# Output projection: transposes half a tile later, first norm ahead of the preceding tile's second, last tile in halves

### What does this kernel compute?

```python
x = x + _layernorm(attention(_layernorm(x)))      # attention ends: out @ w_out.T + b_out
x = x + _layernorm(ffn(_layernorm(x)))            # ffn: spline weights, silu(gate) * up, down
# _layernorm: (x - mean) / sqrt(var + 1e-5) over the 2048 columns
```

### Which lines change?

On VectorE the four evictions of tile `to` and its mean and scale now stand in front of the statistics of tile `to - 1`'s sum. ScalarE's order becomes: first norm of `to`, copies of the transposes of `to - 2`, second norm of `to - 1`. TensorE transposes tile `to - 2` behind column block 1 of tile `to`. For the last tile the first norm, the addition and the second norm are made in halves of 1024 columns, and VectorE adds the upper half.

```diff
@@ sync
                     for to in range(8):
                         y.wait_ge(add_x, to + 1)
+                        if to == 7:
+                            y.wait_ge(add_v, 1)
@@ tensor
                         for hc in range(16):
+                            if to == 7 and hc == 8:
+                                t.wait_ge(norm_b, 9)
...
                             mm.then_inc(o_mm, 1)
-                        if to >= 1:
-                            transposes(to - 1)
+                            if to >= 2 and j == 1:
+                                transposes(to - 2)
+                    transposes(6)
                     transposes(7)
@@ vector
                     def second(to, b):
-                        v.wait_ge(add_x, to + 1)
-                        for j in range(4):
+                        if to < 7:
+                            v.wait_ge(add_x, to + 1)
+                        else:
+                            v.wait_ge(dx_ld[to % 3], 16 * (to // 3 + 1))
+                            v.wait_ge(norm_a, 9)
+                            v.tensor_tensor(xt[to % 3][:, 1024:2048], xt[to % 3][:, 1024:2048],
+                                            yt[to % 2][:, 1024:2048], ALU.add).then_inc(add_v, 1)
+                            v.wait_ge(add_v, 1)
+                        for j in ((0, 1, 2, 3) if to < 7 else (2, 3, 0, 1)):
+                            if to == 7 and j == 0:
+                                v.wait_ge(add_x, to + 1)
                             v.bn_stats(st[2 + to % 2][:, 6 * j:6 * j + 6],
                                        xt[to % 3][:, j * 512:j * 512 + 512]).then_inc(stat, 1)
-                        mean_and_scale(mv[2 + to % 2], st[2 + to % 2], b, 2 * to + 2)
+                        mean_and_scale(mv[2 + to % 2], st[2 + to % 2], b, 2 * to + 3 if to < 7 else 16)
...
                     for to in range(8):
-                        first(to, 0)
-                        first(to, 1)
+                        for q in range(4):
+                            first(to, q)
+                        mean_and_scale(mv[to % 2], st[to % 2], max(14 * to - 7, 0), max(2 * to, 1))
                         if to >= 1:
-                            second(to - 1, 14 * to - 5)
-                        first(to, 2)
-                        first(to, 3)
-                        mean_and_scale(mv[to % 2], st[to % 2], 14 * to, 2 * to + 1)
-                    second(7, 14 * 8 - 7)
+                            second(to - 1, 14 * to)
+                    second(7, 105)
@@ scalar
-                        s.activation(xn[to % 2][:, :], xt[to % 3][:, :], AF.Identity, bias=m[:, 4:5],
-                                     scale=m[:, 3:4]).then_inc(norm_b, 1)
+                        for c, w in ((0, 2048),) if to < 7 else ((0, 1024), (1024, 1024)):
+                            s.activation(xn[to % 2][:, c:c + w], xt[to % 3][:, c:c + w], AF.Identity,
+                                         bias=m[:, 4:5], scale=m[:, 3:4]).then_inc(norm_b, 1)

                     for to in range(8):
-                        if to >= 1:
-                            second(to - 1, 14 * to - 5)
+                        m = mv[to % 2]
+                        deviation(m, max(14 * to - 7, 0))
+                        for c, w in ((0, 2048),) if to < 7 else ((0, 1024), (1024, 1024)):
+                            s.activation(yt[to % 2][:, c:c + w], yt[to % 2][:, c:c + w], AF.Identity,
+                                         bias=m[:, 4:5], scale=m[:, 3:4]).then_inc(norm_a, 1)
                         if to >= 2:
                             store_features(to - 2)
-                        m = mv[to % 2]
-                        deviation(m, 14 * to)
-                        s.activation(yt[to % 2][:, :], yt[to % 2][:, :], AF.Identity, bias=m[:, 4:5],
-                                     scale=m[:, 3:4]).then_inc(norm_a, 1)
-                    second(7, 14 * 8 - 7)
+                        if to >= 1:
+                            second(to - 1, 14 * to)
                     store_features(6)
+                    second(7, 105)
                     store_features(7)
@@ gpsimd
-                        p.tensor_add(xt[to % 3][:, :], xt[to % 3][:, :], yt[to % 2][:, :]).then_inc(add_x, 1)
+                        w = 2048 if to < 7 else 1024
+                        p.tensor_add(xt[to % 3][:, 0:w], xt[to % 3][:, 0:w], yt[to % 2][:, 0:w]).then_inc(add_x, 1)
```

More of the change, by code:

```diff
@@ L921, in build_program @@
                 "bo_ld", "o_mm", "o_ev", "statD", "devD", "norm_a", "add_x", "norm_b", "tr_mmD", "tr_evD")
+            (add_v,) = sems("add_v")
             with nc.Block() as blk:
```

### Where does the old version spend its time?

One profiled execution on the slowest core, in us unless ns is written; L12 is line 12 of the kernel. 1 busy time (PEld: TensorE's weight loads), 2 busy tenths in 40 slices (PEclk: granted clock), 3 DMA queues, 4 the chain that ended last, 5 costly groups with the idle time before them and its releaser, 6 DMA issues. The chain is left out here.

```text
span 1490.9 us, 22037 instructions; the slowest of 8 cores (1477.8 to 1490.9 us)
## 1 busy us (share of the span) xinstructions
PE 1244.0 (83%) x6928; PEld 611.7 (41%) x6928; DVE 628.6 (42%) x1065; ACT 559.5 (38%) x744; POOL 229.1 (15%) x230
## 2 busy tenths in 40 slices
PE   1799999999999999996675598857989865999961
PEld 1454555455555555553343344422333322443431
DVE  1662333333333333342332345543878843222436
ACT  1664333333333333332222223334767742221222
POOL 0001000010001100011100013220434520211332
PEclk9999999999999999998987799988999987999985
DMA  8745455484655744379849363322789766657484
GB/s 184 219 167 79 82 87 89 72 128 69 78 87 100 118 74 74 70 121 110 101 71 143 67 199 113 135 91 60 219 263 281 226 211 225 228 170 252 143 285 168
DMA packets 227977, 210.91 MB, mean 141 GB/s; under 512 B 159740, under 2 KB 194172, under 8 KB 221212
## 3 DMA queue, kind: packets, MB, share of 16 engines
q1 hardware_dynamic: 202508, 153.91, 39.5%
q0 software_dynamic: 25360, 55.59, 19.9%
HBM read 166.46 MB, written 38.80 MB: 138 GB/s over the span
## 5 line engine op out<-in xcount | busy, mean ns | idle before, releaser
L588 PE MATMUL pq<-x2T,wqk 128*128 128x512 bf16 x1536 | 363.1, 385 | 0.0
L859 ACT ACTIVATE probs<-pscore,nmax 128x256 bf16<-128x256 f32 (+7 forms) x128 | 156.2, 1220 | 296.3 <-DVE nmax L881 243.0
L881 DVE TENSOR_REDUCE nmax<-pscore 128x1 f32<-128x256 f32 (+7 forms) x128 | 173.6, 1357 | 195.6 <-PE pscore L803 195.6
L588 PE MATMUL pq<-wvsb,x2T 128*128 128x512 bf16 x1024 | 240.3, 382 | 0.0
L588 PEld LDWEIGHTS pq<-x2T,wqk 128*128 128x128 bf16 x1536 | 149.5, 99 | 158.4 <-issue 9.0
L588 PEld LDWEIGHTS pq<-wvsb,x2T 128*128 128x128 bf16 x1024 | 98.8, 99 | 105.6 <-issue 3.5
L887 DVE RECIPROCAL rsum<-pout 128x1 f32<-128x1 f32 x128 | 21.6, 169 | 257.4 <-PE pout L816 257.4
L816 PE MATMUL pout<-vb,probsT 128*128 128x129 bf16 x1152 | 91.3, 228 | 43.4 <-DMA probsT<-probs 41.5
L816 PEld LDWEIGHTS pout<-vb,probsT 128*128 128x128 bf16 x1152 | 79.8, 102 | 74.8 <-issue 47.0
L801 PE MATMUL pscore<-kT,qT 128*128 128x512 bf16 (+1 forms) x320 | 84.0, 361 | 26.8 <-ACT probs L859 11.8
L1763 DVE TENSOR_TENSOR gact<-gsil,pu 128x512 bf16<-128x512 bf16 x136 | 91.2, 683 | 25.2 <-ACT gsil L1631 8.1
(11 more groups left out here) (145 smaller groups left out, 1453.2 us busy)
## 6 DMA issues: line engine op xcount, KB each, us to landing
xt<-x_row SPq DMA_DIRECT2D x16, 1024.0 KB, 5.6
wqk<-wqk POOLq DMA_DIRECT2D x56, 256.0 KB, 4.5
act<-act_d SPq DMA_DIRECT2D x32, 384.0 KB, 7.4
dtr<-d_tr SPq DMA_DIRECT2D x16, 608.0 KB
xtD<-x_row SPq DMA_DIRECT2D x8, 1024.0 KB, 8.0
xmid<-xtD SPq DMA_DIRECT2D x8, 1024.0 KB, 4.6
gtp<-g_tp SPq DMA_DIRECT2D x34, 240.0 KB
wvsb<-wv POOLq DMA_DIRECT2D x24, 256.0 KB, 4.8
```

The lines of the kernel that those rows point to most:

```text
L588: mm = t.matmul(pq[n % 2][:, :], lhs, rhs, start=(hc == 0), stop=(hc == 15))
L859: s.activation(P[n % 2][:, 0:w], ps[:, 0:w], AF.Exp, bias=nm[:, n % 2:n % 2 + 1], scale=1.0).then_inc(p_ev, 1)
L881: v.tensor_reduce(nm[:, n % 2:n % 2 + 1], ps[:, 0:w], op=ALU.max, axis=AX.X, negate=True).then_inc(mx_ev, 1)
```

### What were the times without the change?

| | |
|---|---|
| time, median of 3 runs | 1491.98 us (1491.47 to 1494.8) |
| profiled execution | 1492.48 us |
| its span, slowest core (7) | 1490.9 us |
| spans of the cores | 1477.8 to 1490.9 us |
| granted TensorE clock, mean of a core | 0.938 to 0.946 |
| TensorE busy | 1244.0 us (83% of the span) |
| VectorE / ScalarE / GpSimd busy | 628.6 / 559.5 / 229.1 us |
| projection matmuls (L973) on core 7 | 855.2 to 990.3 us of the span |
| last copy of this stage (L1027) ends | 1010.8 us |

### What happened to the run time?

The edit hardly moved the run time (+0.47%).

| | before | after |
|---|---|---|
| time, median of 8 runs | 1493.97 us (1491.47 to 1495.84) | 1500.36 us (1495.63 to 1507.21) |
| ratio to before | | 1.0047, 95% interval 1.0028 to 1.0066 |
| profiled execution | 1492.48 us | 1498.79 us |
| span of the slowest core | 1490.9 us (core 7) | 1497.2 us (core 3) |
| tile 1's first matmul to tile 7's last, mean of the cores | 118.9 us | 126.3 us |

The kernel became slower by 0.47%, some 7 us. The last two lines of the table are worked out from each core's timeline; together the stage grew by 6.0 us, which accounts for nearly all of it.

A forecast was written before the change was run, and what follows sets the result against it. The stage was taken as bound by TensorE and what stops it at the transposes. Five periods (+12.5 us), a shorter first period (0.8) and tail (about 1.8) gave about +9.9, intact clock +4; predicted 1500.5 us, range 1495.2 to 1503.8.

The forecast's parts named there:

- the forecast's own sum of 9.9 us: Whole stage: five periods of +2.5 us (+12.5), first period 0.8 shorter, tail about 1.8 shorter, together about +9.9 us.
- the 4 us that it gave for an intact clock: Whole stage: +4 us in all if TensorE's granted clock does not fall behind the waits.
- The norm comes 10.2 us behind the tile's end and TensorE waits 3.3 us: Before each set of transposes: ScalarE's second norm ends at T + 10.2, so TensorE waits 3.3 us instead of 2.0.
- 18.4 us a tile if the clock holds: Loop through TensorE's wait: 10.2 + 1.2 + 7.0 = 18.4 us a tile, against a period of 17.0 before.
- The clock probably does not hold, about 1.1 us a tile: Behind each wait: granted clock falls, as after the earlier 3.32 us wait, losing about 1.1 us, making 19.5 a tile.
- The first period gets 0.8 us shorter: First period of the stage, already slow before: 0.8 us shorter.
- Five periods of +2.5 us: The five periods, each 19.5 us instead of 17.0: +12.5 us together.
- The tail shrinks by 1.8 us: Behind the last tile: T + 20.4 becomes some T + 18.6; halves save 3 us, but copies stand in front.
- The other side that the forecast named: Norms early, TensorE's waits under 2 us, clock holds, transposes hide: 1488 us; faster by over 0.2% had chance 0.07.

### Why was the prediction right?

The measured 1500.36 us lies beside the forecast of 1500.5, but part of that agreement is luck: the baseline stood 2 us higher in the later runs (1493.97 against 1491.98), so the forecast's difference of 8.5 us met a measured one of 6.4 by the medians, about 7 by the ratio. The 8.5 is not the forecast's own sum of 9.9 us either; it lies between that and the 4 us that it gave for an intact clock.

The main cause: the new order on ScalarE finishes a tile's second norm about 9.8 us after the next tile's last matmul, and TensorE's new place for reading it, behind column block 1, comes at 6.9 us. TensorE therefore waited 3.14 to 3.23 us in front of five of the six sets of transposes, where it had waited 2.0 before, and the wait lies on a loop: 18.1 us a tile instead of 17.0. The granted clock, which often fell behind such a wait, added 1.05 us a tile on average. Over five tiles that is 10.6 us (95.5 instead of 84.9, mean of the cores); the period before them gave 3.2 us back and the end behind the last matmul 1.4, which leaves the 6.0 us by which the stage grew. With the transposes alone moved one block later, and everything else of the change kept, the kernel took 1477.3 us, 1.1% less than the kernel before. With useless matmuls put into the wait, which kept the clock up and left the wait, it took 1497.6 us and the stage was only 0.7 us longer than before: the wait is the cause, and the clock that it costs is most of the net loss.

- "The norm comes 10.2 us behind the tile's end and TensorE waits 3.3 us": right; 9.8 and 3.2 in the trace (and 10.2 less the 7.0 of the new place is 3.2 too), for the reason given, ScalarE's queue of first norm, copies, square root and norm in a row. VectorE and the six banks did not bind, as was said: with the same order and the later place TensorE ran without any idle time, 14.7 us a tile.
- "18.4 us a tile if the clock holds": 18.1. The copies and norms were priced well; the transposes give TensorE back after 0.9 us, not 1.2.
- "The clock probably does not hold, about 1.1 us a tile": the size was right and the picture was not. The clock fell behind 23 of the 40 waits of this length (8 cores, 5 tiles each), at 1.4 to 2.9 us a time, mostly 1.7, and cost nothing behind the others. With the useless matmuls in the wait it never fell, and the stage was 5.2 us shorter, 1.05 us for each of the five waits. The Trainium skill, TensorE: Matmul & The Clock Gate, Part 1: The HAM clock gate, says that the activity gate on TensorE's clock passes either half of the pulses or all of them. The stretches here agree, with 0.50 and 1.00, and 0.83 where a stretch holds both.
- "The first period gets 0.8 us shorter": this step was mis-sized. On core 7 it got 2.7 us shorter (from tile 1's first matmul to tile 2's last, 33.4 before and 30.7 after). The preceding tile has no copies in ScalarE's way, so the wait was 1.90 us instead of 3.32, and the clock never fell behind it, on any core: its transposes held TensorE for 0.9 us instead of 1.7, and the matmuls behind them saved another 0.5. The forecast did not say what its 0.8 us was made of.
- "Five periods of +2.5 us": +2.1 on core 7 (95.3 us for the five instead of 84.9). Most of the difference is the 0.3 us of the transposes; the clock cost 1.0 us a tile there, close to the 1.1 that the forecast took.
- "The tail shrinks by 1.8 us" (the stretch from the last matmul to the last copy): 1.45, 20.4 to 19.0 us. The forecast spoke of 3 us of chain saved by halving the last tile. With the last tile whole again the tail was only 0.7 us longer, as ScalarE's copies of tile 6 hold the square root in either case.

So the sum was +9.9 us for the stage, and 6.0 was measured, 6.3 on core 7: every term had the right sign, but the saving in the first period was taken 2 us too small and the cost of the five later ones 2 us too large.

The other side that the forecast named, norms so early that TensorE waits under 2 us, 1488 us, did not come about. How much short waits can give was under-priced all the same: with transposes one block later, which wait for nothing, the kernel took 1477.3 us. And the new order is not the mistake. With the old order and the new place alone the kernel took 1484.0 us: in its timeline VectorE's old order makes a loop of 15.4 us a tile, TensorE at 14.7 us runs ahead of it, and the tail grew to 25.8 us. So the place pays with the old order, and the new order pays with a place one block later. No run has the new order with the transposes where they were, or the old order with the later place, so the two are not priced apart.

### What carries over to other kernels?

When a producer's order and a consumer's place are moved together, write both times from the same event (here the tile's last matmul) and compare them: 9.8 us against 6.9 shows a wait of 3 us where there had been 2, before anything is run. If the consumer is early on a loop, try its next slot first; here one block of 3.5 us turned +0.5% into -1.1%. A wait in front of TensorE costs its length and can cost some of the clock behind it (1.05 us on average behind 3.2 us of waiting here, nothing behind 1.9): price the two apart, and remove the wait (1477.3 us) rather than fill it (1497.6 us).

### What did the runs show of the hardware?

Equal waits had unequal outcomes. Behind waits of 3.14 to 3.23 us the granted clock fell to 0.50 in 23 of 40 cases, on core 7 behind the second, fourth and fifth of its five; with the last tile whole and the same waits, in 24 of 40. Behind the waits of 3.31 to 3.32 us in the kernel before it fell on 7 of the 8 cores; behind waits of 1.90 us after in none of 8, and behind those of 1.6 to 1.7 us before in none of 40. Where it fell during the wait, the 16 transposes took 1.86 us instead of 1.05 and the two blocks behind them up to 9.2 us instead of 7.07. Where it fell only once the transposes had begun, they took 1.05 to 1.41 us and the two blocks 8.4 to 8.8 us. The Trainium skill, TensorE: Matmul & The Clock Gate, HAM oscillation — how this bites in real kernels, describes a loop whose wait drops the clock in every pass; here it was a little more than every second pass, and which ones differed from core to core. Waits with such unequal outcomes also spread the cores: tile 1 to tile 7 took 124.4 to 127.4 us after, and 102.2 us on all eight cores without the waits.
